# New load order, fillers, output pieces and engine orders in an eight-core macaron kernel

## The chip, the cores and the metric

The kernel runs on all 8 cores of one Trainium2 chip. Its time is the device time of the slowest core in microseconds. Cores 0 to 3 lie on one die and cores 4 to 7 on the other. Engines are named as in the profile: PE is TensorE (PEld its weight loads), DVE VectorE, ACT ScalarE, POOL GpSimd, SP SyncE; a q behind a name is that engine's instruction queue.

## The reference

For x of shape (4, 1024, 128), in float32:

```
x = x + 0.5 * ffn(layernorm(x))
x = x + attention(layernorm(x))
x = x + 0.5 * ffn(layernorm(x))

ffn(x):  h = concat(x, -x);  h = s0 * (h @ sign(k0));  h = 2 relu(h)      # 256 -> 512
         h = s1 * (h @ sign(k1));  h = 2 relu(h)                          # 512 -> 512
         return s2 * (h @ sign(k2))                                       # 512 -> 128
attention(x): q, k, v = x Wq' + bq, x Wk' + bk, x Wv' + bv;  qk = q k'
         theta = 0.5 + 0.2 sigmoid(qk) + 0.15 tanh(qk) + 0.1 relu(qk)
         return (softmax(theta) v) Wo' + bo
```

k0, k1 and k2 are boolean; sign is +1 for true and -1 for false.

## The kernel before, in words

Each core has one half (512 tokens) of one of the four batch entries as its queries, and all 1024 tokens of that entry as keys and values. So it computes the first feed-forward network for 1024 tokens, the attention for its 512 queries, and the second feed-forward network for those 512.

The tokens are taken in groups of 256 (two tiles of 128). Groups 0 to 3 are the 1024 tokens of the first network, 4 and 5 are the 512 of the second. For one group the work is: `transpose_x` on PE (line 855), a copy of the result by ACT (`x_high`, line 366) and the rounding rest by DVE (`x_low`, line 589), so that each product is done once with the high part (HI) and once with the low part (LO). `layer_0` (line 881) makes two banks of 512 columns, (g, 0) and (g, 1), with two matmuls of 256 columns for each part; ACT and DVE make `h1` of them (`hidden_1`, lines 371 and 613). `layer_1` (line 898) has 32 matmuls for a group, `hidden_2` is on lines 376 and 619, and `layer_2` (lines 910 and 916) has 8 or 16. `transpose_ffn` (line 940) turns the result back, and DVE adds it to x (line 625; for group 5 by tile of 128 tokens, line 634). The moments of the layer norm are DVE's too (lines 599 and 606).

The attention has 8 tiles (h, j): half h of the keys, query tile j. `scores` (line 972) makes 512 columns, DVE and ACT make the weights out of relu, two tanh and an exp (lines 669, 409, 414, 680, 687, 418), PE transposes between (line 980) and multiplies with the values (`attend`, line 989).

Before the first group can run, the weights are made. s is widened over the partitions by a small matmul (line 837), DVE derives signs and a centring matrix from it (lines 523 to 536), `raw_weights` (line 542) takes the difference of the two halves of k0 in two instructions, each half of the result goes through one PE product (`centre_weights`, line 843), and ACT (line 343) and DVE (line 548) copy them to `w0`. `middle_weights` expands k1: a quarter on ACT (line 349), a quarter on DVE (line 555), the rest on POOL (line 317).

The order of each engine is written out by hand, as one long list of calls for each engine; every call waits for its inputs on semaphores, and an engine does nothing behind a call that waits. The lists at the top of the file (orders and PSUM banks of the tiles) say which count of a semaphore a call waits for. In PE's calls `free=` is an additional wait ahead of the others and `late=` one behind them; most keep a bank from being overwritten before its readers are done. `keep_warm(n)` (line 995) issues n matmuls of 128 columns on zeros, which nothing reads. There are 27 of these, all ahead of the first `layer_0`.

The loads: SP's queue issues, in this order, s, the first two tiles of x, half of k1, the next two tiles of x, the rest of k1, the last four tiles of x, w, b, bo and k2 (lines 264 to 273). ACT's queue issues k0 (line 339). At the end SP waits for the sum of group 4 and issues the output of tiles 0 and 1 (line 276), then waits for both tiles of group 5 and issues tiles 2 and 3 (line 278), and waits for both outputs.

Of the kernel before, what the change touches and what calls it, by code (L numbers as in the profile page):

```python
# [17 lines left out]
HI, LO = 0, 1  # L18


class Signal:
# [13 lines left out]
WO_BANK = 3  # L35
W_QUERY_BANK = 2
W_VAL_BANK = 0
W0_BANK = {0: 1, 1: 2}
X_BANK = {0: 0, 1: 2, 2: 2, 3: 5, 4: 3, 5: 5}
Z1_BANK = {(0, 0): 1, (0, 1): 0, (1, 0): 3, (1, 1): 4, (2, 0): 3, (2, 1): 1, (3, 0): 0, (3, 1): 5, (4, 0): 5, (4, 1):  # L40
    6, (5, 0): 4, (5, 1): 5}
Z2_BANK = {(0, 0): 1, (0, 1): 4, (1, 0): 3, (1, 1): 6, (2, 0): 6, (2, 1): 3, (3, 0): 5, (3, 1): 2, (4, 0): 3, (4, 1):
    0, (5, 0): 6, (5, 1): 4}
Y_BANK = {0: 5, 1: 2, 2: 0, 3: 5, 4: 3}
FFN_BANK = {0: 0, 1: 0, 2: 0, 3: 5, 4: 3}
Y_TILE_BANK = (6, 0)
# [18 lines left out]
LAYER_0 = [(0, 0), (0, 1), (1, 1), (1, 0), (3, 1), (2, 0), (2, 1), (3, 0), (4, 0), (4, 1), (5, 0), (5, 1)]  # L65
LAYER_1 = [(1, 0), (0, 0), (1, 1), (0, 1), (2, 0), (2, 1), (3, 0), (3, 1), (4, 0), (4, 1), (5, 0), (5, 1)]
LAYER_2 = [1, 0, 2, 3, 4]
TRANSPOSE_X = [0, 1, 2, 3, 4, 5]
TRANSPOSE_FFN = [1, 0, 2, 3, 4]
TRANSPOSE_KEYS = [1, 0, 2, 3]  # L70
QUERIES = [1, 0]
SCORES = [(0, 2), (0, 1), (0, 0), (0, 3), (1, 0), (1, 1), (1, 2), (1, 3)]
TRANSPOSE_THETA = [(0, 2), (0, 0), (0, 1), (1, 0), (1, 1), (1, 2), (0, 3), (1, 3)]
ATTEND = [(0, 2), (0, 1), (0, 0), (1, 1), (1, 0), (1, 2), (0, 3), (1, 3)]
X_HI = [0, 1, 3, 2, 4, 5]
H1_HI = [(0, 0), (0, 1), (1, 0), (1, 1), (3, 1), (2, 0), (2, 1), (3, 0), (4, 0), (4, 1), (5, 0), (5, 1)]
# [12 lines left out]
H2_LO = [(1, 0), (0, 0), (1, 1), (0, 1), (2, 0), (2, 1), (3, 0), (3, 1), (4, 1), (4, 0), (5, 0), (5, 1)]
# [4 lines left out]
RELU_MAX = [(0, 2), (0, 1), (0, 0), (0, 3), (1, 0), (1, 1), (1, 2), (1, 3)]  # L94
MAXIMUM_STEP = [0, 2, 1, 3]
SHIFT_ADD = [(0, 2), (0, 1), (0, 0), (1, 0), (1, 1), (1, 2), (0, 3), (1, 3)]
ADD_TANH_FULL = [(0, 2), (0, 1), (0, 0), (1, 0), (1, 1), (1, 2), (0, 3), (1, 3)]
JOIN_HALVES = [1, 0, 2, 3]
RECIPROCAL_SUM = [1, 0, 2, 3]
ATTENTION_OUT = [1, 0, 2, 3]  # L100
TOKEN_FACTOR = [3, 2, 0, 1, 4, 5]
RECIPROCAL_STD = [1, 0, 2, 3]


def macaron_kernel(nc, x, w, b, bo, k0, k1, k2, s, out):
    CHUNKS, CH, D = x.shape
    F1, F2 = k0.shape[1], k1.shape[1]
# [10 lines left out]
    out_d = out.rearrange("(p j) d -> p j d", j=NJ)  # L118
# [9 lines left out]
    with ExitStack() as ctx:  # L128
# [9 lines left out]
        x_sb = sb("x_sb", [P, ALL, D])  # L138
# [1056 lines left out]
```

## Time and profile before

| | us |
|---|---|
| median of 3 runs (lowest, highest) | 73.48 (73.45, 73.54) |
| the profiled execution's own time | 72.73 |
| its span, first to last instruction, slowest core (core 2) | 70.9 |
| spans of the 8 cores | 69.4 to 70.9 |
| PE busy on core 2 | 66.9 (94%) |
| DVE, ACT, POOL busy | 51.5, 38.8, 13.3 |

The span is what one core's instructions cover; the execution's own time is 1.83 us above the longest span. A busy PE means that some matmul is in its pipeline; since the ends of matmuls are modelled, the starts and the counts tell more about its pace than the busy time does. In the chain of waits each piece is the work that held up the next one.

### The profile page before, as it was taken

To read this page: it belongs to the slowest core of one execution; us is meant where nothing else is said; L and a number is where in the kernel's file an instruction comes from. 1 tells how busy PE (TensorE), PEld (TensorE's weight loads), DVE (VectorE), ACT (ScalarE), POOL (GpSimd) and SP (SyncE) were. 2 spreads that over 40 slices of the span, in tenths; PEclk is the share of its full clock that TensorE was granted. 3 is DMA by queue.
4 is the path that set the end of the run, shared out by engine and by line. 5 is a ranking of instruction groups with operands and counts; after the bars stand their busy time and mean duration, and the time that the engine had idled before them with its cause. 6 is when DMAs were issued, how large, how long until landed. Compare 5 with 4: busy or idle time off the path is not lost.

```text
span 70.9 us, 1543 instructions; the slowest of 8 cores (69.4 to 70.9 us)
## 1 busy us (share of the span) xinstructions
PE 66.9 (94%) x496; PEld 60.6 (85%) x496; DVE 51.5 (73%) x158; ACT 38.8 (55%) x87; POOL 13.3 (19%) x37
## 2 busy tenths in 40 slices
PE   4998999999999999999999999999999999999950
PEld 4876999999999999998546758969999998999940
DVE  2385289979627588876899999999995548386360
ACT  3335484064546243358499999998837623543400
POOL 4000450381660025100540000000001400024000
PEclk9999999999999999999999999999999999999998
DMA  0759500000000000000000000000000000000004
GB/s 0 217 84 249 149 4 0 0 14 0 0 0 0 0 0 9 0 0 0 0 0 0 5 0 0 9 0 0 0 0 0 0 9 5 0 0 0 0 6 142
DMA packets 2107, 1.60 MB, mean 23 GB/s; under 512 B 307, under 2 KB 1972, under 8 KB 2100
## 3 DMA queue, kind: packets, MB, share of 16 engines
q1 hardware_dynamic: 1828, 1.38, 7.2%
q10 hardware_dynamic: 272, 0.13, 0.8%
q8 instruction: 4, 0.07, 0.4%
q14 instruction: 3, 0.02, 0.1%
HBM read 1.25 MB, written 0.26 MB: 21 GB/s over the span
## 4 chain that ended last, share of the span: by engine, by line
PE 86%; DMA 7%; SPq 2%; DVE 1%; issue 1%; DVEq 0%
PE bank L898 32%; PE bank L989 10%; PE bank L972 10%; PE bank L881 9%; PE bank L910 7%; DMA x_sb<-x_dram 7%; PE bank L980 5%; PE bank L956 3%; PE bank L855 2%; PE bank L940 2%; PE bank L964 1%; PE bank L947 1%; PE bank L916 1%; DVE x_sb L634 1%; SPq L266 1%
## 5 line engine op out<-in xcount | busy, mean ns | idle before, releaser
L898 PE MATMUL bank<-h,w 128*128 128x256 f32 x192 | 26.2, 284 | 0.0
L898 PEld LDWEIGHTS bank<-h,w 128*128 128x128 f32 x192 | 24.0, 189 | 0.2 <-issue 0.2
L376 ACT ACTIVATE h<-bank 128x512 fp32r<-128x512 f32 x12 | 7.2, 598 | 12.8 <-PE bank L898 12.8
L619 DVE SCALAR_TENSOR_TENSOR h<-bank,h 128x512 fp32r<-128x512 f32 x12 | 8.1, 682 | 3.9 <-ACT h L376 3.9
L613 DVE SCALAR_TENSOR_TENSOR h<-bank,h 128x512 fp32r<-128x512 f32 x12 | 8.1, 684 | 3.8 <-ACT h L371 3.6
L881 PE MATMUL bank<-x_t,w 128*128 128x256 f32 x48 | 9.2, 319 | 0.0
L371 ACT ACTIVATE h<-bank 128x512 fp32r<-128x512 f32 x12 | 7.0, 599 | 3.1 <-PE bank L881 3.0
L989 PE MATMUL bank<-v_ones,p_t 128*128 128x130 f32 x64 | 8.4, 277 | 0.0
L972 PE MATMUL bank<-key_t,query_t 128*128 128x512 f32 x16 | 7.8, 600 | 0.0
L989 PEld LDWEIGHTS bank<-v_ones,p_t 128*128 128x128 f32 x64 | 7.7, 191 | 0.1
L881 PEld LDWEIGHTS bank<-x_t,w 128*128 128x128 f32 x48 | 7.6, 218 | 0.1
L295 POOL TENSOR_TENSOR token_scale<-ffn_mean_var,eps_mhalf 128x2 f32<-128x2 f32 x6 | 1.2, 196 | 30.7 <-DVE ffn_mean_var L606 30.7
L910 PE MATMUL bank<-h,w 128*128 128x256 f32 x40 | 6.8, 288 | 0.0
L680 DVE SCALAR_TENSOR_TENSOR terms<-terms,row_max,tanh_h 128x512 f32<-128x512 f32 x8 | 5.9, 748 | 0.0
L366 ACT ACTIVATE x_t<-bank 128x256 fp32r<-128x256 f32 x6 | 2.2, 384 | 6.4 <-PE bank L855 6.4
L910 PEld LDWEIGHTS bank<-h,w 128*128 128x128 f32 x40 | 5.6, 189 | 0.0
L687 DVE SCALAR_TENSOR_TENSOR terms<-tanh_f,terms 128x512 f32<-128x512 f32 x8 | 5.4, 686 | 0.0
L418 ACT ACTIVATE p_t<-bank 128x512 f32<-128x512 f32 x8 | 4.8, 598 | 1.0 <-PE bank L980 1.0
L589 DVE TENSOR_TENSOR x_t<-bank,x_t 128x256 fp32r<-128x256 f32 x6 | 2.5, 420 | 3.4 <-ACT x_t L366 3.4
L414 ACT ACTIVATE tanh_f<-bank 128x512 f32<-128x512 f32 x8 | 5.0, 622 | 0.0
L409 ACT ACTIVATE tanh_h<-bank 128x512 f32<-128x512 f32 x8 | 4.9, 634 | 0.0
L980 PEld LDWEIGHTS bank<-ident,terms 128*128 128x128 f32 x32 | 3.6, 140 | 1.1 <-issue 0.5
(91 smaller groups left out, 92.3 us busy)
## 6 DMA issues: line engine op xcount, KB each, us to landing
x_sb<-x_dram SPq DMA_DIRECT2D x2, 128.0 KB, 3.7
k_u<-k_dram SPq DMA_DIRECT2D x2, 128.0 KB, 4.0
x_sb<-x_dram SPq DMA_DIRECT2D x1, 256.0 KB, 5.5
w_raw<-w_dram SPq DMA_DIRECT2D x1, 256.0 KB
out_dram<-x_sb SPq DMA_DIRECT2D x2, 128.0 KB, 1.7
k_u<-k_dram ACTq DMA_DIRECT2D x1, 128.0 KB, 2.7
k_u<-k_dram SPq DMA_DIRECT2D x1, 64.0 KB, 4.8
s_row<-s_dram SPq DMA_DIRECT2D x1, 0.0 KB
```

Of the source, the lines that this page charges most:

```text
L371: nc.scalar.activation(out_ap, z, ACT.Relu).then_inc(h1_hi.sem, 1)
L376: nc.scalar.activation(out_ap, z, ACT.Relu).then_inc(h2_hi.sem, 1)
L613: nc.vector.scalar_tensor_tensor(low, z, 0.0, high.bitcast(F32), ALU.max, ALU.subtract).then_inc(h1_lo.sem, 1)
L619: nc.vector.scalar_tensor_tensor(low, z, 0.0, high.bitcast(F32), ALU.max, ALU.subtract).then_inc(h2_lo.sem, 1)
L680: nc.vector.scalar_tensor_tensor(terms[:, h, j, :], terms[:, h, j, :], row_max[:, h, j:j + 1], tanh_h[:, h, j, :], ALU.subtract, ALU.add). ...
L687: nc.vector.scalar_tensor_tensor(terms[:, h, j, :], tanh_f[:, h, j, :], K_TANH / (K_SIGMOID / 2), terms[:, h, j, :], ALU.mult, ALU.add).th ...
L881: last = nc.tensor.matmul(bank[Z1_BANK[g, p]][:, i * PAIR:(i + 1) * PAIR], w0[:, 2 * p + i, :], x_t[:, slot(g), part, :], start=(part == H ...
L898: last = nc.tensor.matmul(bank[Z2_BANK[g, p]][:, i * PAIR:(i + 1) * PAIR], w1[:, t, 2 * p + i, :], h1[:, slot(g), part, t, :], start=(half ...
L910: last = nc.tensor.matmul(bank[Y_BANK[g]][:, 0:PAIR], w2[:, t, :], h2[:, slot(g), part, t, :], start=(t == 0 and part == HI), stop=(t == T ...
L972: nc.tensor.matmul(bank[S_BANK[h, j]][:], query_t[:, j * P:(j + 1) * P], key_t[:, h, :], start=True, stop=True).then_inc(s_ps.sem, 1)
L980: last = nc.tensor.transpose(bank[THETA_BANK[h, j]][:, cols], terms[:, h, j, cols], ident[:])
L989: last = nc.tensor.matmul(bank[ATT_BANK[h, j]][:, 0:VW], p_t[:, h, j, t * P:(t + 1) * P], v_ones[:, h * NJ + t, :], start=(t == 0), stop=( ...
```

## The change

Five things, all in the orders and none in the arithmetic:

- SP's queue begins with the first two tiles of x; b and bo come next, ahead of the first half of k1. s moves to the head of ACT's queue, ahead of k0.
- The fillers: 9 instead of 8 between the small matmul on s and the first transposes, and 4 instead of 6 behind `centre_weights`; 26 in all instead of 27.
- The output leaves in three pieces: tiles 0 and 1 as before, tile 2 from ACT's queue as soon as DVE has finished it, tile 3 from SP's queue.
- Every engine's order and nearly every PSUM bank is another one. In the first stage PE does both parts of `layer_0(0, 0)` before it transposes group 1, and transposes group 3 before group 2; ACT does `middle_weights` behind `x_high(1)`; DVE puts `ffn_moments(0)` between the two `raw_weights`, and `magnitudes` ahead of the first `hidden_1`.
- In the attention, query tiles 1 and 0 come first instead of 2, 1 and 0, and the last tile is (1, 2) instead of (1, 3).

The core of the diff:

```diff
         def _(sp):
-            sp.dma_start(s_row[:], s.rearrange("(a i) -> a i", a=1)).then_inc(s_in, 16)
             sp.dma_start(x_sb[:, 0:2, :], x_d[0][:, 0:2, :]).then_inc(x_in[0], 16)
+            sp.dma_start(b_col[:], b.rearrange("p (i a) -> p i a", a=1)).then_inc(w_in, 16)
+            sp.dma_start(bo_row[:], bo.rearrange("(a d) -> a d", a=1)).then_inc(w_in, 16)
             sp.dma_start(k1_u8[:, 0:2, :], k1_rows[:, 0:2, :]).then_inc(k1_in[0], 16)
             sp.dma_start(x_sb[:, 2:4, :], x_d[0][:, 2:4, :]).then_inc(x_in[1], 16)
             sp.dma_start(k1_u8[:, 2:T1, :], k1_rows[:, 2:T1, :]).then_inc(k1_in[1], 16)
             sp.dma_start(x_sb[:, 4:8, :], x_d[1]).then_inc(x_in[2], 16)
             sp.dma_start(w_raw[:], w.rearrange("i e d -> e i d")).then_inc(w_in, 16)
-            sp.dma_start(b_col[:], b.rearrange("p (i a) -> p i a", a=1)).then_inc(w_in, 16)
-            sp.dma_start(bo_row[:], bo.rearrange("(a d) -> a d", a=1)).then_inc(w_in, 16)
             sp.dma_start(k2_u8[:], k2.rearrange("(p t) d -> p t d", p=P)).then_inc(k2_in, 16)
...
-            sp.wait_ge(last_res_done.sem, 2)
-            sp.dma_start(out_d[:, 2:4, :], x_sb[:, 2:4, :]).then_inc(out_done, 16)
-            sp.wait_ge(out_done, 2 * 16)
+            sp.wait_ge(*last_res_done[1])
+            sp.dma_start(out_d[:, 3:4, :], x_sb[:, 3:4, :]).then_inc(out_done, 16)
+            sp.wait_ge(out_done, 3 * 16)
...
         def _(act):
+            act.dma_start(s_row[:], s.rearrange("(a i) -> a i", a=1)).then_inc(s_in, 16)
             act.dma_start(k0_u8[:], k0.rearrange("(a p) f -> p a f", p=P)).then_inc(k0_in, 16)
...
             x_high(0)
             first_weights(0)
+            x_high(1)
             middle_weights()
-            x_high(1)
             hidden_1(0, 0)
             hidden_1(0, 1)
+            x_high(3)
             hidden_1(1, 0)
-            x_high(3)
             x_high(2)
             hidden_1(1, 1)
...
             ffn_out(4)
+            act.wait_ge(*last_res_done[0])
+            act.dma_start(out_d[:, 2:3, :], x_sb[:, 2:3, :]).then_inc(out_done, 16)
...
             centring_matrix()
             raw_weights(0)
+            ffn_moments(0)
             raw_weights(1)
-            ffn_moments(0)
+            ffn_statistics(0)
             x_low(0)
             first_weights(1)
+            ffn_moments(1)
+            x_low(1)
             middle_weights()
-            x_low(1)
+            magnitudes()
+            ffn_statistics(1)
             hidden_1(0, 0)
+            hidden_1(0, 1)
             ffn_moments(2)
-            magnitudes()
-            hidden_1(1, 0)
...
             widen_scales()
-            keep_warm(8)
+            keep_warm(9)
             transpose_x(0, free=s_copied[0])
             keep_warm(3)
             centre_weights(0)
             centre_weights(1)
-            keep_warm(6)
+            keep_warm(4)
             layer_0(0, 0, HI, free=w0_by_act[0])
-            transpose_x(1, free=w0_by_dve[1])
+            layer_0(0, 0, LO)
+            transpose_x(1, late=w0_by_dve[1])
             layer_0(0, 1, HI, free=x_lo[0])
-            layer_0(0, 0, LO)
             layer_0(0, 1, LO)
             layer_0(1, 0, HI)
-            layer_0(1, 1, HI)
+            layer_0(1, 1, HI, late=x_lo[1])
             layer_0(1, 1, LO)
+            transpose_x(3)
             layer_0(1, 0, LO)
-            transpose_x(2, free=x_lo[1])
-            transpose_x(3)
-            layer_1(0, 0, 0, HI, late=h1_lo[0, 0])
+            transpose_x(2)
+            layer_1(0, 0, 0, HI)
+            layer_0(3, 1, HI, free=h1_lo[0, 0])
             layer_1(0, 0, 0, LO)
-            layer_1(1, 1, 0, HI)
-            layer_1(1, 1, 0, LO)
-            layer_1(1, 0, 0, HI, late=h1_lo[1, 0])
-            layer_0(3, 1, HI, late=x_lo[3])
+            layer_1(0, 0, 1, HI)
+            layer_1(0, 1, 0, HI, late=x_lo[3])
+            layer_1(0, 1, 0, LO)
+            layer_1(1, 1, 0, HI, late=h1_lo[0, 1])
...
             layer_0(5, 1, LO)
-            layer_1(4, 1, 1, LO)
-            layer_1(5, 1, 0, HI, late=h1_lo[5, 0])
+            layer_2(4, 0, HI, late=h2_lo[4, 0])
+            layer_1(5, 1, 0, HI, free=both_done[3])
+            layer_1(5, 0, 0, HI, late=h1_lo[5, 0])
             layer_1(5, 0, 0, LO)
             layer_1(5, 0, 1, HI)
+            layer_1(5, 1, 0, LO)
             layer_1(5, 0, 1, LO)
-            layer_1(5, 1, 0, LO)
             layer_1(5, 1, 1, HI)
+            layer_2(4, 0, LO)
             layer_1(5, 1, 1, LO)
-            layer_2(4, 0, HI, late=h2_lo[4, 0])
-            layer_2(4, 0, LO)
             layer_2(4, 1, HI)
             layer_2(4, 1, LO)
             layer_2_by_token(0, free=h2_lo[5, 0])
```

## Rows read from the trace of the kernel before

**Rows 1.** Spans and mean granted TensorE clock of two cores

```profile
core 2: 70.9 us, clock 0.995
...
core 4: 69.4 us, clock 1.000
```

**Rows 2.** Busy time by stretch on core 2: PE, PEld, DVE, ACT, POOL, clock, DMA

```profile
8.00:67.00 59.00, 59.00 (x447) 53.64 (x446) 46.80 (x138) 35.67 (x82) 12.52 (x28) 1.00 0.01 3
40.00:48.00 8.00, 8.00 (x51) 5.86 (x49) 8.00 (x21) 7.78 (x20) 0.00 (x0) 1.00 0.01 3
```

**Rows 3.** Chain of waits of core 2: start, us, what

```profile
1.98 4.72 DMA x_sb<-x_dram
...
7.50 2.29 PE bank L881 x14
...
61.69 3.79 PE bank L898 x32
```

**Rows 4.** Chain of waits of core 4 in the first stage

```profile
6.47 1.75 PE bank L881 x14
```

**Rows 5.** Timeline of core 2, first 13 us: PE

```profile
2.67 1.03 PE L995 MATMUL bank<-zeros 128*128 128x128 bf16 x8
...
3.79 0.28 PEld L855 LDWEIGHTS bank<-ident,x_sb 128*128 128x128 f32 x2 [0.36 <-issue]
...
6.84 0.66 PE L855 MATMUL bank<-ident,x_sb 128*128 128x128 f32 x2 [0.30 <-DMA x_sb<-x_dram]
...
9.98 2.68 PE L898 MATMUL bank<-h,w 128*128 128x256 f32 x20
```

**Rows 6.** What SP's and ACT's queues issue on core 2; issue of k0 to landing

```profile
0.72 0.41 ACTq L339 DMA_DIRECT2D k_u<-k_dram  x1
0.73 0.33 SPq L264 DMA_DIRECT2D s_row<-s_dram  x1
1.11 0.36 SPq L265 DMA_DIRECT2D x_sb<-x_dram  x1
...
3.88 0.50 SPq L271 DMA_DIRECT2D b_col<-b_dram  x1
...
k_u<-k_dram ACTq DMA_DIRECT2D x1, 128.0 KB, 2.7
```

**Rows 7.** Timeline of core 2: the raw weights on DVE

```profile
3.58 0.75 DVE L542 TENSOR_TENSOR w_raw<-k_u 128x256 fp32r<-128x256 uint8 x2
```

**Rows 8.** Timeline of core 4, first stage: PE's second transposes, ACT and DVE

```profile
5.41 0.54 DVE L555 TENSOR_SCALAR w<-k_u,sign_2n 128x512 fp32r<-128x512 uint8 x1
...
6.02 0.45 PE L855 MATMUL bank<-ident,x_sb 128*128 128x128 f32 x2
...
6.93 0.43 DVE L589 TENSOR_TENSOR x_t<-bank,x_t 128x256 fp32r<-128x256 f32 x1 [0.99 <-ACT x_t L366]
```

**Rows 9.** Timeline of core 4 from 8 to 11 us: DVE back to back, and PE

```profile
8.22 0.48 DVE L599 BATCH_NORM_STATS2 ffn_stats<-x_sb 128x6 f32<-128x128 f32 x2
8.46 2.68 PE L898 MATMUL bank<-h,w 128*128 128x256 f32 x20
8.62 0.14 DVE L561 TENSOR_TENSOR mag<-s_col,sign_both 128x2 f32<-128x2 f32 x1
...
9.12 0.68 DVE L613 SCALAR_TENSOR_TENSOR h<-bank,h 128x512 fp32r<-128x512 f32 x1
9.72 0.24 DVE L606 BATCH_NORM_AGGREGATE ffn_mean_var<-ffn_stats 128x2 f32<-128x6 f32 x2
9.87 0.52 DVE L570 TENSOR_REDUCE w_sum<-w_raw 128x3 f32<-128x384 f32 x1
```

**Rows 10.** The end of core 2: timeline, and the last wait of SP's queue

```profile
68.16 0.65 DVE L634 SCALAR_TENSOR_TENSOR x_sb<-bank,token_scale,x_sb 128x128 f32<-128x128 f32 x2
68.83 0.34 SPq L278 DMA_DIRECT2D out_dram<-x_sb  x1
...
SPq L128 <- DMA out_dram<-x_sb: 1.4, 1, 1.4
```

More of the change, by code:

```diff
@@ L1023, in _ @@
+            layer_0(3, 1, LO)
+            layer_0(3, 0, HI, late=h1_lo[1, 1])
+            layer_1(0, 0, 1, LO)
+            layer_0(2, 0, HI, late=x_lo[2])
+            layer_0(2, 0, LO)
             layer_1(1, 0, 0, HI, late=h1_lo[1, 0])
-            layer_0(3, 1, HI, late=x_lo[3])
-            layer_1(1, 1, 1, HI)
+            layer_0(3, 0, LO)
             layer_1(1, 0, 0, LO)
             layer_1(1, 0, 1, HI)
+            layer_0(2, 1, HI, late=h1_lo[2, 0])
             layer_1(1, 0, 1, LO)
-            layer_0(3, 1, LO)
@@ L1030, in _ @@
[L1030 to L1035 removed]
+            layer_1(1, 1, 0, LO)
+            layer_1(1, 1, 1, HI)
             layer_1(1, 1, 1, LO)
[L1037 to L1040 removed]
+            layer_2(1, 0, HI, free=h1_lo[3, 1])
@@ L1041, in _ @@
             layer_2(1, 0, LO)
+            layer_2(0, 0, HI, late=h2_lo[1, 0])
             layer_0(2, 1, LO)
[L1043 to L1052 removed]
+            layer_2(1, 1, HI)
@@ L1115, in _ @@
+            transpose_x(4, late=p_done[0, 3])
             attend(0, 3, free=both_done[1])
-            layer_0(4, 0, HI, free=both_done[2])
+            transpose_theta(1, 2, free=tanh_h_done[1, 2])
+            layer_0(4, 0, HI, free=both_done[0])
             layer_0(4, 0, LO)
-            layer_0(4, 1, HI, late=p_done[1, 3])
+            layer_0(4, 1, HI, late=x_lo[4])
             layer_0(4, 1, LO)
-            attend(1, 3, late=half_0_saved[3])
-            layer_1(4, 0, 0, HI, free=x_lo[4])
+            attend(1, 2, free=p_done[1, 2])
@@ L1122, in _ @@
+            layer_1(4, 0, 0, HI, free=half_0_saved[2])
             layer_1(4, 0, 0, LO)
-            layer_1(4, 1, 0, HI, late=both_done[3])
-            transpose_x(5, free=h1_lo[4, 0])
+            layer_1(4, 0, 1, HI)
+            layer_1(4, 0, 1, LO)
+            layer_1(4, 1, 0, HI, late=both_done[2])
+            transpose_x(5, free=h1_lo[4, 1])
             layer_1(4, 1, 0, LO)
-            layer_1(4, 0, 1, HI)
-            layer_0(5, 0, HI, free=tanh_f_done[1, 3])
+            layer_1(4, 1, 1, HI)
```

388 lines of the change are left out of this document (185 added, 203 removed).

## The prediction

> **What bounds the kernel now.** I read the spans of the cores first, then the busy time by stretch, then the chain of waits of the slowest and of the fastest core, then the timeline of the first 11 us on both. The cores differ by 1.5 us [rows 1], and the time is that of the slowest. From 8 to 67 us PE has no idle time [rows 2], and its 32 matmuls of 256 columns in a row take 3.79 us, 0.118 each, which is 2.4 GHz [rows 3]. So two thirds of the way the end is set by PE's work alone, and that work does not change. What differs between cores is when the dense part begins: the first `layer_1` starts at 9.98 us on core 2 [rows 5] and at 8.46 on core 4 [rows 9], 1.52 apart, as the spans are. What can move the time is therefore the first 10 us, a new wait in the middle, and the end behind PE.
>
> In the first stage core 2 is late twice. Its group 1 of x lands 4.72 us after the issue at 1.98, so that PE can transpose it only at 6.84, where core 4 does so at 6.02 [rows 3, 5, 8]. Then 14 matmuls of `layer_0` take 2.29 us on core 2 against 1.75 on core 4 [rows 3, 4]: 0.164 and 0.125 each, where 0.118 is the full pace and 256 columns at 1.2 GHz would take 0.213. Core 2 thus does part of these at the lower level, although its granted clock is 0.995 over the span [rows 1]. From 6.84 to the first `layer_1` core 2 takes 3.14, core 4 takes 2.44 from its 6.02.
>
> **Fillers and x first.** On core 2 PE stands idle for 0.36 ahead of the transposes of group 0, which begin at 3.79 instead of about 3.5 [rows 5]. Behind the change x is issued at 0.73, not 1.11 [rows 6], and lands some 0.38 earlier; a ninth filler (0.107: 128 columns at 1.2 GHz) ends at 3.60, so the transposes start there with no hole. In itself this gains nothing: the raw weights and the centring come behind it. k0 is issued 0.38 later, behind s on ACT's queue (s takes 0.33 there if it takes what it took on SP's [rows 6]). `raw_weights` began at 3.58 behind the centring matrix [rows 7]; it would now begin between 3.58 and 3.9. Between its halves stand the moments of group 0, a pitch of 0.40 (8.22 to 8.62 in [rows 9]), so the second centring product starts at about 4.85 to 5.2 instead of 4.9: 0 to 0.3 of a new hole behind the three fillers. I take `layer_0(0, 0)` as unchanged in time, from -0.1 to +0.3. Two fillers fewer behind it cost and gain nothing, as PE waits for `w0` there.
>
> **The clock.** This is what the missing hole may bring. Core 4, which had no such hole, does its 14 matmuls at almost the full pace; core 2, with 0.36 of hole, does most of its own at half [rows 4, 5]. If PE is busy without a hole and is granted the upper level earlier, the stage is limited by other things (below). If the hole only moves behind the centring, the level rises as late as now. The Trainium skill (TensorE: Matmul & The Clock Gate, Part 1) says that the gate follows how busy PE has lately been and decides at moments that don't start with the kernel, so the same kernel can rise early or late. By that rule the better fillers help some cores in some runs and never all; the two cores here agree with it.
>
> **Group 1 of x.** It leaves SP's queue behind x (0.36), b (0.50), bo (about s's 0.33) and half of k1, not behind s, x and the same half of k1 [rows 6]: with 0.05 between issues the issue moves from 1.98 to about 2.5. What the queue loses is bounded by 0.5 (landing follows issue) and by 0 (the traffic of all loads held the landing: 4.72 us passed, where k0, issued first, took 2.7 [rows 6]). Both ends are possible; as most of the 4.72 is not the queue's, I take half, +0.25: the transposes of group 1 start at 7.09 on core 2. PE's own chain would be ready at 6.3 (full pace) to 7.0 (half), the low part of `layer_0(0, 0)` now done by then (2 matmuls, 0.24 or 0.43), so the load still decides.
>
> The Trainium skill (DMA: Bandwidth & Descriptors, Specifications) calls for at least 512 B in a transfer, with a read-modify-write below. b is 128 pieces of 12 B, and they now stand ahead of k1 and group 1. By that rule the delay is the 0.5 or more; no row here prices them in that place.
>
> **From there to `layer_1`.** With the new order DVE has more ahead of the first low part of `h1`. From the transposes to the start of `x_low(1)`: 6.02 to 6.93 on core 4, 0.91 [rows 8]. Then, by pitches of [rows 8, 9]: `x_low` 0.35, `middle_weights` 0.47 (0.54 less the overlap that neighbours show), `magnitudes` 0.50 (8.62 to 9.12), statistics 0.15 (9.72 to 9.87), two `hidden_1` of 0.60 (9.12 to 9.72), moments 0.40, and `x_low(3)` until its end 0.43: 3.50. PE may start `layer_1(0, 1)` only then (`late=x_lo[3]`), and has 14 matmuls of the dense part in front of it, 1.65. So the dense part in effect starts 0.91 + 3.50 - 1.65 = 2.76 behind the transposes of group 1 at full pace: 9.85, or 0.13 before the 9.98 of now. At the lower level until 8.8 PE itself is the limit: I count 3.0, the present 3.14 less part of the two matmuls that are done before: 10.09, or +0.11. ACT's `middle_weights` now follows `x_high(1)`, where it was hidden in the wait for x, and puts the first `hidden_1` 0.8 later; it is hidden now by the same DVE chain.
>
> **The middle.** DVE is full and ACT nearly so from 40 to 48 us [rows 2]. Between the new calls I followed, with pitches of 0.48 for ACT's and 0.65 for DVE's 512 columns, which tile each PE call waits for: tiles come in the order in which PE asks for them, with waits of 0.1 or less, and the last tile's softmax (1, 2) lies beside `transpose_x(4)` and `attend(0, 3)`. I take 0. The bounds are -0.3 (PE's small gaps there go) and +0.4 (one tile comes late by most of an ACT or DVE operation, and PE, with all behind it in order, waits).
>
> **The end.** PE's last products and DVE's last two sums stay as they are. `layer_2(4)` is partly moved ahead of the last `layer_1`, which leaves 18 matmuls and transposes, some 1.8 us, between it and the product that needs the last `h2`; relu, rest and latencies need 1.6. The last issue is at 68.83, takes 0.34, and SP then waits 1.4 for the landing [rows 10]. The last piece is now 64 KB instead of 128, in pieces of 512 B. The other 64 KB go 0.3 earlier from ACT, beside it. Bounds: 0 (all is latency) and -0.3; I take -0.1.
>
> **The sum.** With an earlier clock: -0.13 and -0.1, -0.23. Of the profiled 72.73 (70.9 of span and 1.83 around) this makes 72.50; the median of the runs is 73.48, 0.75 above, so other executions lose more in the same places, and I set the same difference against it: **73.25**. A measurement here tells 0.2%, 0.15 us, from no change.
>
> **The rivals.**
> - **The hole only moves.** k0 lands later and the second centring product waits; the clock rises as late as now. +0.11 - 0.1: 73.5. For it: k0's issue is 0.38 later and the moments now stand between the two halves [rows 6, 7]. Against: k0 landed at 3.4 (0.72 + 2.7, [rows 6]), 0.2 before its first use. Chance 0.22.
> - **Group 1 of x comes late**, and the time is longer. With the full 0.5 of the queue the dense part starts at 7.34 + 2.76 = 10.1 (+0.12) at full pace, +0.36 at the lower one; with 0.3 more for the small pieces of b and a wait for group 3's x, which PE now transposes before `layer_0(1, 0)` is finished, +0.4 to +0.7: 73.8 to 74.1. It decides from a landing some 0.4 later than now. For it: the issue is later for certain, and the slowest cores are those with late loads [rows 1, 3]. Chance 0.30.
> - **A large gain.** The executions behind the median of 73.48 lose 0.75 more than the profiled one; if that is a level that rises later still, because PE stood idle at 3.5 and again before 6.84 [rows 5], the new fillers and the low part done earlier take both holes away: -0.7, 72.8. Chance 0.15.
> - The forecast itself, -0.1 to -0.45: chance 0.33.
>
> **The numbers.** Faster by over 0.2%: the forecast's 0.33, less a little at its edge, and the large gain's 0.15, together 0.46. Slower: the late load's 0.30, less its small cases, and an edge of the first rival, 0.31. The same: 0.23. The range holds the large gain and the late load up to +0.4: 72.75 to 73.9.
>
> **What would show it.** In the changed trace: PE's transposes of group 0 at 3.6 on all cores, with no idle time ahead; `centre_weights` without a hole or with one (the first rival); the pace of the 14 matmuls of `layer_0`, 1.7 us or 2.3; the landing of group 1 of x; the start of `layer_1` on the slowest core, 9.85 against 9.98; PE still with no idle time from 10 to 67 us; the last wait of SP 0.1 shorter. The forecast is wrong if the slowest core's group 1 lands after 7.2, if PE waits in the attention for more than 0.3 in all, or if PE's time from `layer_1` to the end is not that of before.

## The result, and the profile after

The changed kernel is slower. Its median is 74.89 us (74.47 to 75.13, 6 runs) against 73.51 for the kernel before beside it (72.67 to 74.10, 6 runs); the ratio is 1.0215, with an interval of 1.0168 to 1.0262. A repeat gave 1.0225 (1.0141 to 1.0309). The profiled execution took 75.13 us, 1.83 above its longest span, 73.3. Forecast were 73.25 and a range of 72.75 to 73.9. The ratios and the means of spans leave out executions in which a die ran at a lower clock and also those at full clock that took over 1.5% more than the fastest of the same kernel, which falls unevenly (10 of 24 of before beside e2, none of e2's 10), so "all" gives the ratio of mean times over every execution at full clock.

For the changed kernel "all" is 1.019, and 1.0177 (1.0105 to 1.025) in the repeat: the loss is clear either way, at about 2%.

| | before | after |
|---|---|---|
| spans of the 8 cores in the profiled execution | 69.4 to 70.9 | 70.5 to 73.3 |
| span, mean over cores and executions | 70.6 | 71.9 |
| span of the slowest core, mean over executions | 71.4 | 73.1 |
| landing of k0, 8 cores | 2.93 to 3.55 | 3.47 to 5.26 |
| start of the first `layer_1`, 8 cores | 8.46 to 9.98 | 8.96 to 12.13 |
| mean of these starts | 9.23 | 10.08 |
| from there to the end of the span, mean of 8 | 61.15 | 61.60 |

The last two rows split the loss of a mean core in this execution: 0.85 ahead of the first `layer_1`, where the dense part begins, and 0.45 behind it. First the spans of the changed kernel, to be held against [rows 1]:

```profile
core 0: 70.5 us, clock 0.993
core 1: 73.3 us, clock 1.000
...
core 6: 72.9 us, clock 1.000
```

Cores 0 and 7 lie within the spans of before, the other six above them, and cores 1 and 6 far above. The granted clock of these two reads 1.000 over the span, and yet their first 12 us have the pace of 1.2 GHz, as the rows below show: this column does not tell the level of the first stage, the distance from matmul to matmul does. The chain of waits of core 1, to be held against [rows 3, 4], has in its first 9 us (start, us, what):

```profile
0.74 0.49 ACTq L338
...
1.26 4.01 DMA k_u<-k_dram
...
5.63 0.48 DVE ffn_stats L602 x2
6.11 0.34 DVE w_raw L545
...
6.58 0.55 PE bank L846
...
8.97 2.22 PE bank L884 x10
```

The last thing to come is not x, as it was, but k0: 4.01 us from the issue to the landing at 5.26. ACT's queue first issued s (line 338, 0.49), so k0 left at 1.26 instead of 0.72 [rows 6]; that is 0.5 of a delay of 2.2 on this core, whose k0 landed at 3.06 before. Then the new order of DVE is seen: between the two raw weights stand the moments of group 0. `layer_0` takes 0.222 for each matmul (2.22 for 10), which is the lower level, where core 2 of before had 0.164 and core 4 0.125. Now PE's timeline on the same core; lines have moved by 3, so line 858 is `transpose_x`, 998 the fillers, 846 `centre_weights`, 884 `layer_0` and 901 `layer_1`:

```profile
3.61 0.63 PE L858 MATMUL bank<-ident,x_sb 128*128 128x128 f32 x2
4.03 0.53 PE L998 MATMUL bank<-zeros 128*128 128x128 bf16 x3
5.86 0.55 PE L846 MATMUL bank<-w_raw,centring 128*128 128x256 f32 x1 [1.30 <-DVE w_raw L545]
6.58 0.55 PE L846 MATMUL bank<-w_raw,centring 128*128 128x256 f32 x1 [0.17 <-DVE w_raw L545]
6.94 0.65 PE L998 MATMUL bank<-zeros 128*128 128x128 bf16 x4
7.34 1.20 PE L884 MATMUL bank<-x_t,w 128*128 128x256 f32 x4
8.35 0.63 PE L858 MATMUL bank<-ident,x_sb 128*128 128x128 f32 x2
...
12.13 0.75 PE L901 MATMUL bank<-h,w 128*128 128x256 f32 x4
```

and the same on core 0:

```profile
3.60 0.63 PE L858 MATMUL bank<-ident,x_sb 128*128 128x128 f32 x2
4.03 0.53 PE L998 MATMUL bank<-zeros 128*128 128x128 bf16 x3
4.32 0.90 PE L846 MATMUL bank<-w_raw,centring 128*128 128x256 f32 x2
5.06 0.40 PE L998 MATMUL bank<-zeros 128*128 128x128 bf16 x4
5.34 0.71 PE L884 MATMUL bank<-x_t,w 128*128 128x256 f32 x4
5.89 0.38 PE L858 MATMUL bank<-ident,x_sb 128*128 128x128 f32 x2
...
8.96 0.72 PE L901 MATMUL bank<-h,w 128*128 128x256 f32 x4
```

The transposes of group 0 start at 3.60 on both, with no idle time ahead: the hole of [rows 5] is gone. It has come back behind the three fillers, as 1.30 and 0.17 on core 1. What follows differs twice. `layer_0` begins at 7.34 instead of 5.34, 2.00 later; and from there to `layer_1` core 1 takes 4.79, core 0 3.62, 1.17 more. The four matmuls of line 884 stand 1.01 ahead of the next transpose on core 1 and 0.55 on core 0: one runs at 1.2 GHz, the other at 2.4. By the pitch of its matmuls (the distance between starts, 0.12 or 0.21 for 256 columns) core 0 reaches the upper level at 5.1, core 1 only at 12.3 and core 6 at 11.9; before, all eight had it between 5.3 and 8.8. So core 1 is 3.2 us behind core 0 at the first `layer_1`: 2.0 of it are there when `layer_0` begins, by the wait for k0, and 1.2 come in the matmuls behind, which run at the lower level. 2.8 of it stay to the end of the span.

DVE on core 1 shows the wait itself and the work that stands between the two halves:

```profile
5.29 0.43 DVE L545 TENSOR_TENSOR w_raw<-k_u 128x256 fp32r<-128x256 uint8 x1 [1.62 <-DMA k_u<-k_dram]
5.63 0.48 DVE L602 BATCH_NORM_STATS2 ffn_stats<-x_sb 128x6 f32<-128x128 f32 x2
6.03 0.41 DVE L545 TENSOR_TENSOR w_raw<-k_u 128x256 fp32r<-128x256 uint8 x1
```

Lastly the dense part, core 1 from 40 to 48 us (columns as in [rows 2]):

```profile
40.00:48.00 8.00, 8.00 (x42) 5.03 (x41) 7.84 (x18) 7.55 (x17) 0.00 (x0) 1.00 0.00 1
```

PE still counts as busy all the time, and DVE and ACT have some idle time where DVE had none. That does not show that it keeps its pace: from the first `scores` to the first `layer_0` of group 4 every core now takes 20.49, where every core took 20.11. Two pairs of starts show it (line 972 and 975 are `scores`, 881 and 884 `layer_0`), on core 2 of before:

```profile
33.98 0.61 PE L972 MATMUL bank<-key_t,query_t 128*128 128x512 f32 x1
...
54.09 0.36 PE L881 MATMUL bank<-x_t,w 128*128 128x256 f32 x1
```

and on core 1 of the changed kernel:

```profile
36.32 0.60 PE L975 MATMUL bank<-key_t,query_t 128*128 128x512 f32 x1
...
56.81 0.36 PE L884 MATMUL bank<-x_t,w 128*128 128x256 f32 x1
```

The busy time hides waits shorter than a matmul's modelled length. They can be seen on core 0 where pieces of equal work stand behind one another:

```profile
39.96 0.61 PE L959 MATMUL bank<-w_val,key_t 128*128 128x128 f32 x4
40.40 1.02 PE L975 MATMUL bank<-key_t,query_t 128*128 128x512 f32 x2
41.26 0.60 PE L983 MATMUL bank<-ident,terms 128*128 128x128 f32 x4
41.70 1.02 PE L975 MATMUL bank<-key_t,query_t 128*128 128x512 f32 x2
42.64 0.63 PE L983 MATMUL bank<-ident,terms 128*128 128x128 f32 x4
```

Two matmuls of 512 columns take 0.86 from start to next start (40.40 to 41.26) and 0.94 the second time (41.70 to 42.64): 0.08 lost, in a row that shows no idle time. The stretch behind, from `layer_0` of group 4 to the start of the last matmul, became shorter, 13.98 to 13.77. The one ahead, from the first `layer_1` to the first `scores`, became longer on the mean core, 24.12 to 24.45.

### The profile page after: what moved, and what is told of

It is laid out like the page before. It is cut to its first block, busy times and chain, and to the rows that moved or that the text cites. A ratio compares the mean times of both kernels' runs of the same rounds, so it can differ in the third digit from the quotient of the medians.

```text
span 73.3 us, 1541 instructions; the slowest of 8 cores (70.5 to 73.3 us)
## 1 busy us (share of the span) xinstructions
PE 68.4 (93%) x495; PEld 61.7 (84%) x495; DVE 51.7 (70%) x158; ACT 39.0 (53%) x87; POOL 13.4 (18%) x37
## 3 DMA queue, kind: packets, MB, share of 16 engines
q1 hardware_dynamic: 1826, 1.31, 6.3%
HBM read 1.25 MB, written 0.26 MB: 21 GB/s over the span
## 4 chain that ended last, share of the span: by engine, by line
PE 86%; DMA 5%; DVE 2%; issue 1%; ACTq 1%; DVEq 0%
PE bank L901 31%; PE bank L884 10%; PE bank L992 10%; PE bank L975 10%; PE bank L913 7%; DMA k_u<-k_dram 5%; PE bank L983 5%; PE bank L959 3%; PE bank L858 2%; PE bank L943 2%; PE bank L967 1%; PE bank L919 1%; PE bank L950 1%; DVE x_sb L637 1%; PE bank L846 1%
## 5 line engine op out<-in xcount | busy, mean ns | idle before, releaser
L884 PE MATMUL bank<-x_t,w 128*128 128x256 f32 x48 | 10.1, 342 | 0.0
L884 PEld LDWEIGHTS bank<-x_t,w 128*128 128x128 f32 x48 | 8.3, 235 | 0.0
L983 PE MATMUL bank<-ident,terms 128*128 128x128 f32 x32 | 4.7, 274 | 0.0
```

The lines of the kernel that those rows point to most:

```text
L884: last = nc.tensor.matmul(bank[Z1_BANK[g, p]][:, i * PAIR:(i + 1) * PAIR], w0[:, 2 * p + i, :], x_t[:, slot(g), part, :], start=(part == H ...
L983: last = nc.tensor.transpose(bank[THETA_BANK[h, j]][:, cols], terms[:, h, j, cols], ident[:])
```

## The experiments

Means of spans are over the eight cores and the executions of a kernel. On every chip used the kernel before had 70.53 to 70.63, its slowest core 71.3 to 71.6. A difference of two mean spans is uncertain by about 0.2. Ratios are to the kernel before on the same chip.

### Loads or orders

**e1**: the changed kernel with the loads of before, that is without the first four changes of the diff (s and k0 back, b and bo behind w). **e2**: the opposite, the kernel before with the new loads only.

> The changed kernel with the loads of before (s and x on SP, k0 alone on ACT, b and bo behind w), all else new. Theory 'k0 late': k0 lands by 3.6 us on every core, PE's wait ahead of centre_weights (1.5 us on the slowest core) goes, and the time falls from 74.9 to about 73.9. What is left above 73.5 (0.4 to 0.7) is the orders' part. Theory 'orders alone': the loads don't matter and the time stays at 74.7 or more.

> The kernel before with the new order of loads alone. Theory 'k0 late': on one or two of the eight cores k0 lands after 4.5 us, the first matmul of layer_0 starts that much later there, and the time is 74.3 to 74.7 (+0.8 to +1.2). Theory 'orders alone': 73.5.

| | ratio | all | mean span | slowest core |
|---|---|---|---|---|
| before | | | 70.63 | 71.45 |
| changed | 1.0215 | 1.019 | 71.93 | 73.07 |
| e1, new orders alone | 1.0095 (1.0043 to 1.0147) | 1.0046 (0.9992 to 1.01) | 71.40 | 72.09 |
| e2, new loads alone | 1.0094 (1.0055 to 1.0133) | 1.0019 (0.9978 to 1.0061) | 70.91 | 72.06 |

Both parts are needed for the loss of 2%. From the changed kernel to e1 the old loads give back 0.53 of the mean span and 0.98 of the slowest; what is left to before, 0.77 and 0.64, is the orders'. The orders' loss in the mean span is clear (0.66, give or take 0.2, over all executions). That the new loads cost time in the orders of before is not shown: over all executions e2 is 0.12 above before in the mean span, give or take 0.22. In e1 k0 lands at 2.84 to 3.74, and PE goes through `centre_weights` without a wait; its core 6, whose group 1 of x landed latest (7.06), shows:

```profile
4.52 0.89 PE L846 MATMUL bank<-w_raw,centring 128*128 128x256 f32 x2
...
7.10 0.44 PE L858 MATMUL bank<-ident,x_sb 128*128 128x128 f32 x2 [0.36 <-DMA x_sb<-x_dram]
```

In e2 k0 landed at 3.57 to 4.02 in the profiled execution, on no core after the 4.5 that the theory wanted, though its loads are those of the changed kernel; so its lateness differs from one execution to the next. One core still had its first `layer_1` at 10.96, but by its group 1 of x, which landed at 7.02.

### Which load holds k0

**e3**: the changed kernel with b and bo back behind w, x at the head of SP's queue and s on ACT's.

```diff
             sp.dma_start(x_sb[:, 0:2, :], x_d[0][:, 0:2, :]).then_inc(x_in[0], 16)
-            sp.dma_start(b_col[:], ...)
-            sp.dma_start(bo_row[:], ...)
...
             sp.dma_start(w_raw[:], w.rearrange("i e d -> e i d")).then_inc(w_in, 16)
+            sp.dma_start(b_col[:], ...)
+            sp.dma_start(bo_row[:], ...)
```

> The changed kernel with b and bo behind w again; x still leads SP's queue and s and k0 share ACT's. If the 128 pieces of 12 B of b hold up k0 on the shared DMA engines, k0 lands by 3.9 on every core and the time is 73.9 to 74.2. If it is x's lead and s ahead of k0 that delay k0, k0 still lands late on some core and the time stays within 0.2 of 74.9.

1.0296 (1.0181 to 1.0411), all 1.0229: slower still, by 0.56 in the mean span (72.49), which neither side of the expectation had. k0 landed at 4.06 to 5.70, late on all eight cores (mean 4.90, where the changed kernel has 3.96 and the kernel before 3.19). Core 4's timeline:

```profile
4.03 0.53 PE L998 MATMUL bank<-zeros 128*128 128x128 bf16 x3
6.00 0.55 PE L846 MATMUL bank<-w_raw,centring 128*128 128x256 f32 x1 [1.44 <-DVE w_raw L545]
```

Without b and bo the first half of k1 (128 KB) is issued right behind x, at 1.16 and so ahead of k0 at 1.23, where the changed kernel issues it at 2.0 to 2.1. So the small loads do not delay k0; by keeping k1 off it they help it.

**e5**: the kernel before with x and s swapped on SP's queue; k0 stays the first and only load of ACT's.

```diff
-            sp.dma_start(s_row[:], s.rearrange("(a i) -> a i", a=1)).then_inc(s_in, 16)
             sp.dma_start(x_sb[:, 0:2, :], x_d[0][:, 0:2, :]).then_inc(x_in[0], 16)
+            sp.dma_start(s_row[:], s.rearrange("(a i) -> a i", a=1)).then_inc(s_in, 16)
```

> The kernel before with x ahead of s on SP's queue; k0 stays alone on ACT's, b and bo stay last. If s ahead of k0 on ACT's queue is what made k0 late, k0 lands here by 3.5 us on all cores as before, s's matmul moves from 2.15 to about 2.55, the centring and with it centre_weights by 0.3 to 0.4, and the time is 0.1 to 0.3 above before. If x's lead itself holds up k0 on the shared DMA engines, k0 lands after 4 us on some core and the time is 0.5 or more above.

1.0065 (1.0012 to 1.0118), all 1.0007, mean span 71.33. k0's issue has not moved, and its DMA takes 3.3 on the slowest core instead of the 2.7 of [rows 6]:

```profile
k_u<-k_dram ACTq DMA_DIRECT2D x1, 128.0 KB, 3.3
```

Its mean landing is 3.73 instead of 3.19, where the other kernels with the old loads had 3.2 to 3.4. So x alone, issued 0.4 earlier on the other queue, costs k0 0.3 to 0.5: what SP's queue issues ahead of or beside k0 counts nearly as much as the 0.5 by which its own issue moved on ACT's. But no core of e5 had k0 after 4.03. (The longer time of this kernel is mostly another wait: s now lands behind x, and the transposes, which wait for the widened scales, start at 4.6 to 5.3.) The Trainium skill (DMA: Bandwidth & Descriptors, Queues, rings and completion order) says that both queues have their rings on the same 16 DMA engines, which take packets from them in turn, and that a transfer's completion is written only behind every earlier write of its engine, across queues. By that rule a load on one queue can delay the completion of one on the other; e3 and e5 agree.

The traces also tell how k0 is late, since they name the queue of each packet (q1 is SP's, q10 ACT's), though not its engine. Of ACT's 274 packets on core 1 of the changed kernel, 223 ran before 3.5 us, and these ran from 3.5 to 5.3:

```profile
q1 hardware_dynamic: 245, 0.23, 54.6%
q10 hardware_dynamic: 51, 0.02, 9.3%
```

On core 0 q10 has none in this stretch. On the late cores of e17, with the window to 5.5, it has 11 to 68, on the others and on every core of before none. So a late k0 is not a slow transfer as a whole: most of its packets are done by 3.3, and the rest, 4 to 25% of them, come 1 to 2 us behind.

**e6**: the kernel before with b and bo directly behind x, s first and k0 alone on ACT's queue.

```diff
             sp.dma_start(x_sb[:, 0:2, :], x_d[0][:, 0:2, :]).then_inc(x_in[0], 16)
+            sp.dma_start(b_col[:], ...)
+            sp.dma_start(bo_row[:], ...)
...
-            sp.dma_start(b_col[:], ...)
-            sp.dma_start(bo_row[:], ...)
```

> The kernel before with b and bo directly behind x on SP's queue, s still first, k0 alone on ACT's. It prices the 128 small pieces of b ahead of k1 and of group 1 of x. By the prediction's rival the landing of group 1 moves by 0.25 to 0.5 or more and the time by +0.2 to +0.5; by what e3 showed (the time rose when b moved back) b there holds k1 away from k0 and x, and the time is that of before or 0.2 less.

0.9993 (0.992 to 1.0067), all 0.9987, mean span 70.50. The 128 pieces of 12 B ahead of k1 and of group 1 of x cost no time that can be measured. Group 1 was issued 0.7 to 0.8 later and landed 0.35 later on the mean core (6.29 for 5.95). The Trainium skill (DMA: Bandwidth & Descriptors, Specifications) names 512 B as the least size of a transfer for full rate, and by that rule the prediction put the delay of group 1 at 0.5 or more; the measured 0.35 is less than the move of the issue alone.

### The output

**e4**: the kernel before with the output in three pieces as in the diff.

> The kernel before with the output in three pieces on two queues alone. By the sum of the prediction 0.1 us faster (73.4), bounds 0 and -0.3; the wait of SP for the landing falls from 1.4 to 1.3. A rival: the piece on ACT's queue costs the end as much as it gives, 73.5 or 0.1 above.

0.9994 (0.9928 to 1.006), all 0.9968, mean span 70.59 against 70.63. This interval is too wide for the 0.1 that was forecast. The traces can tell it: from the start of the last matmul to the end of the span the seven profiled executions with the output in two pieces take 2.96 on the mean core, the twelve with three pieces 2.88. In the changed kernel the landings are 1.7 for tile 2 and 1.8 for tiles 0 and 1, half the bytes in nearly the same time:

```profile
out_dram<-x_sb SPq DMA_DIRECT2D x1, 128.0 KB, 1.8
...
out_dram<-x_sb ACTq DMA_DIRECT2D x1, 64.0 KB, 1.7
```

### Where the orders lose

Three edits, each made on e1 alone.

**e7**, DVE's and ACT's order in the first stage:

```diff
             raw_weights(0)
-            ffn_moments(0)
             raw_weights(1)
+            ffn_moments(0)
             ffn_statistics(0)
             x_low(0)
             first_weights(1)
+            middle_weights()
             ffn_moments(1)
             x_low(1)
-            middle_weights()
-            magnitudes()
-            ffn_statistics(1)
             hidden_1(0, 0)
             hidden_1(0, 1)
+            magnitudes()
+            ffn_statistics(1)
...
-            x_high(1)
             middle_weights()
+            x_high(1)
             hidden_1(0, 0)
```

> The changed kernel with the loads of before, and in the first stage DVE's two raw_weights together, DVE's middle_weights ahead of x_low(1) and its magnitudes and statistics(1) behind hidden_1(0, 1), and ACT's middle_weights ahead of x_high(1). If DVE's chain from group 1's transposes to the low part of h1 holds up the start of the dense part, layer_1 starts 0.3 to 0.6 sooner behind these transposes than in e1, and the time is 0.3 to 0.5 below e1. If PE's clock and the loads alone set the start, it is within 0.1 of e1.

**e8**, a free bank for one tile of the attention, so that its transposes wait for no reader:

```diff
-THETA_BANK = {(0, 0): 1, ...
+THETA_BANK = {(0, 0): 7, ...
...
-            transpose_theta(0, 0, late=p_done[0, 1])
+            transpose_theta(0, 0)
             scores(1, 2, late=value_done[0])
-            values(2, late=p_done[0, 0])
+            values(2, late=p_done[0, 1])
```

> The changed kernel with the loads of before, and the transposed tile (0, 0) of the attention in bank 7, which nothing uses by then, so that PE no longer waits for the exp of (0, 1) before it, nor for that of (0, 0) before values(2). From the first scores to the second network PE took 20.1 us before and 20.5 behind the change. If these two waits are the cause, the stretch falls by 0.15 to 0.3; if DVE and ACT as such are the limit, PE waits at the next tile instead and it stays at 20.5.

**e9**, a free bank for the transposes of group 3, so that `layer_1(0, 1)` no longer waits for `x_low(3)`:

```diff
-X_BANK = {0: 0, 1: 2, 2: 5, 3: 4, ...
+X_BANK = {0: 0, 1: 2, 2: 5, 3: 7, ...
...
-            layer_1(0, 1, 0, HI, late=x_lo[3])
+            layer_1(0, 1, 0, HI)
```

> The changed kernel with the loads of before, and the transposes of group 3 in bank 7, which is free by then, so that PE no longer waits for x_low(3) ahead of layer_1(0, 1). The prediction had this wait as the end of DVE's chain. If it sets the pace, the mean span over all cores falls by 0.2 to 0.4 against e1's 71.4, on cores with the upper clock first. If the product only waits for the low part of h1 of (0, 0), which DVE makes before, it falls by 0.1 or less.

| on top of e1 (71.40) | ratio to before | all | mean span | gained |
|---|---|---|---|---|
| e7 | 1.0049 (0.9984 to 1.0114) | 1.0008 | 70.93 | 0.47 |
| e8 | 1.0036 (0.9988 to 1.0084) | 1.0005 | 71.09 | 0.31 |
| e9 | 1.0062 (1.0012 to 1.0111) | 1.0027 | 71.10 | 0.30 |

Each gain is uncertain by about 0.2. e8 shortens the stretch from `scores` to `layer_0` of group 4 from 20.49 to 20.36 on all cores, 0.13 of its 0.31. e7 and e9 act ahead of it: from the first `layer_1` to the first `scores` the mean core of e1 takes 24.48, of e7 24.22, of e9 24.36 and of before 24.12. The rest is not found in one place.

**e10**: e1 with e7, e8 and e9 together. **e12**: e10 with b and bo directly behind x.

> The changed kernel with the loads of before and all three mends of its orders: the first stage of e7 (mean span over all cores -0.47 against e1), bank 7 for tile (0, 0) of e8 (-0.31) and bank 7 for group 3 of e9. If the three are separate costs they add up: mean span 70.4 to 70.6, equal to before (70.6), or below it by the 0.2 that the second network gains. If they are one cost seen three times, it stays at 70.9 and the time 0.3 above before.

> e10 with b and bo directly behind x on SP's queue, s still first and k0 alone on ACT's, as in e6, which measured no change against before. Expected within 0.15 of e10 in the mean span; more than that below it would say that b keeps the traffic of k1 off k0 and x here as it does when x leads.

e10 has 0.99 (0.9855 to 0.9945), e12 0.9902 (0.985 to 0.9955), both on one chip. The mean span of e10 is 70.59, that of the kernel before 70.58 (70.75 and 70.61 over all executions): the three edits together take back all or nearly all of the orders' loss of 0.8. Its core 1 shows it, by its span:

```profile
core 1: 69.7 us, clock 0.997
```

and from PE's timeline, where the first `layer_1` stands:

```profile
8.68 0.48 PE L901 MATMUL bank<-h,w 128*128 128x256 f32 x2
```

From there to the end 61.0 are left, where core 0 of the changed kernel needs 61.5 (70.5 less 8.96). The means of the eight cores say the same: 61.13 in e10, 61.60 in the changed kernel, 61.15 in before; and from the first `layer_1` to the first `scores` e10 takes 24.15. The 1% is no gain of the kernel: with all ten executions of e10 and all 25 of before its ratio is 0.9989 (0.9918 to 1.0059), and e12's 0.9972 (0.9912 to 1.0032). The kernel nearest to e10, e14 below, had no gain on another chip either.

### The clock

**e13**: the changed kernel with 8 instead of 3 fillers ahead of `centre_weights`. k0 stays late; PE is busy for most of the wait.

```diff
             transpose_x(0, free=s_copied[0])
-            keep_warm(3)
+            keep_warm(8)
             centre_weights(0)
```

> The changed kernel, its loads and all, with 8 instead of 3 fillers between the transposes of group 0 and centre_weights. They end at about 4.9 us, so PE has no hole there unless k0 lands after 4.4, and on cores with k0 at 3.5 centre_weights comes 0.5 later. If the clock is a large part of the loss, cores whose k0 lands between 3.6 and 4.5 reach the upper level before 8 us, and the mean span stays at 71.9 or falls in spite of the 0.5; the slowest core, with k0 after 4.7, still loses. If k0's landing alone makes the loss, the mean span rises by 0.2 to 0.5.

1.0115 (1.0064 to 1.0167), all 1.0056, mean span 71.30 against 71.93 for the changed kernel, slowest core 72.24 against 73.07. So about half of the whole loss in the mean span goes away with work that nothing reads. Two of its cores have a late k0 (4.77 and 4.75), and they part (PE's timeline on each, with its heading):

```profile
core 2 of [0, 1, 2, 3, 4, 5, 6, 7], span 71.0 us
...
4.04 0.81 PE L998 MATMUL bank<-zeros 128*128 128x128 bf16 x8
5.37 0.36 PE L846 MATMUL bank<-w_raw,centring 128*128 128x256 f32 x1 [0.53 <-DVE w_raw L545]
...
9.63 0.73 PE L901 MATMUL bank<-h,w 128*128 128x256 f32 x4
...
core 7 of [0, 1, 2, 3, 4, 5, 6, 7], span 72.2 us
...
4.03 1.06 PE L998 MATMUL bank<-zeros 128*128 128x128 bf16 x8
5.35 0.55 PE L846 MATMUL bank<-w_raw,centring 128*128 128x256 f32 x1 [0.25 <-DVE w_raw L545]
...
10.94 0.73 PE L901 MATMUL bank<-h,w 128*128 128x256 f32 x4
```

Core 2 reached the upper level within the fillers (its eight take 0.81, core 7's 1.06), core 7 only at 10.2. With the same k0 and `centre_weights` within 0.02, `layer_1` starts 1.31 apart, and of that 1.1 to 1.2 are left at the end of the spans. That is the clock's price in this stage, with the load taken out of it, on one pair of cores. The Trainium skill (TensorE: Matmul & The Clock Gate, Part 1) says that the lower level is the default and that lasting work releases it, at moments that don't start with the kernel; the two cores, with the same work up to there and unequal levels, agree.

The same on the kernel before. **e11** and its repeat **e16** have 12 fillers ahead of the first transposes instead of 8; **e15** has 10 behind `centre_weights` instead of 6; **e14** is e10 with 12 instead of 9 ahead.

```diff
             widen_scales()
-            keep_warm(8)
+            keep_warm(12)
```

> The kernel before with 12 instead of 8 fillers ahead of the transposes of group 0, so that these start at 3.93 and PE stands idle before them only where x lands later. Theory 'the hole keeps the clock down': layer_0 is done at the upper level on more of the eight cores, the cores that begin the dense part after 10.5 go, and the time is 0.1 to 0.4 below before. Theory 'fillers only take time': the 0.43 of fillers delays the cores that had x early, the mean span rises by 0.1 to 0.3 and the time is the same or 0.2 above.

> The kernel of e11 again. If the fillers ahead of the first transposes keep TensorE's clock up, the mean span over all cores is 70.1 to 70.3 again, 0.3 to 0.4 below before, and the ratio 0.985 to 0.995. If e11 was a lucky draw of three, as e14's missing gain says, the mean span is 70.5 to 70.7 and the ratio within 0.5% of 1.

> The kernel before with the same four additional fillers as in e11, but behind centre_weights (10 instead of 6). If it is the place that counts, PE still stands idle ahead of the transposes of group 0, the clock rises as in before, and the fillers delay layer_0 by up to 0.3: the mean span is 70.6 to 70.9, the ratio 1.00 to 1.005. If only their number counts, it gains like e11: 70.2, 0.985.

> e10 with 12 instead of 9 fillers ahead of the transposes of group 0. e11 gained 0.37 in the mean span over before and 1.5% in time. If the clock gains here as much, the mean span is 70.2 to 70.3 and the time 72.5 to 72.8, ratio 0.98 to 0.985, as e11. If e10's orders leave DVE's chain as the limit of the first stage, the earlier clock brings half of it, ratio 0.985 to 0.99.

| | ratio | all | mean span | slowest core |
|---|---|---|---|---|
| e11 | 0.9852 (0.9792 to 0.9912) | 0.9885 (0.9789 to 0.9981) | 70.21 | 70.83 |
| e16, the same kernel | 0.9988 (0.9943 to 1.0033) | 0.9935 (0.9883 to 0.9987) | 70.34 | 71.29 |
| e15 | 0.9997 (0.9943 to 1.0051) | 0.998 (0.9923 to 1.0037) | 70.63 | 71.53 |
| e14 | 1.0016 (0.9953 to 1.0078) | 0.9983 (0.9925 to 1.0041) | 70.64 | 71.66 |

With 12 fillers ahead all cores of e11 reach the full pace between 5.0 and 7.4 us, and the mean core gains 0.37, in e16 0.24. The first time of 1.5% did not come again; over all executions both runs show a gain, of 1.1% and 0.6%. In the profiled execution of e16 the time is set by a core whose x is late, which no filler helps; core 4:

```profile
4.89 0.66 PE L855 MATMUL bank<-ident,x_sb 128*128 128x128 f32 x2 [0.76 <-DMA x_sb<-x_dram]
```

Four fillers more behind `centre_weights` gain nothing (e15; its `layer_0` starts at 6.09 on the mean core, not at 5.65): the place counts, not the number. In e14, on top of e10, no gain can be measured.

**e17** is the changed kernel once more.

> The changed kernel as it is, beside the runs of before on this chip. Mean span 71.8 to 72.0 against 70.6, ratio 1.02, k0 on at least one core after 4.5 us. If the chip made the difference, the ratio is below 1.015, and the parts measured on other chips (e1 +0.8 of the mean span for the orders, +0.5 for the loads) don't add up to it.

1.0225 (1.0141 to 1.0309), all 1.0177, mean span 71.87. k0 lands at 4.95 to 5.55 on four of the eight cores, and their `layer_1` starts at 12.41, 11.79, 10.83 and 11.05. On the other four (3.49 to 3.84) it starts at 9.5 to 10.0. So which cores are hit changes from execution to execution: two of eight in the changed kernel's first profile, four here, two in e13, none in e2.

## Why the prediction was wrong, point by point

- **What bounds the kernel.** Held: what differs between cores is when the dense part begins (8.96 on the core with 70.5, 12.13 on the one with 73.3), and most of the slowest core's loss lies there.
- **Fillers and x first.** The transposes of group 0 start at 3.60 to 3.92 on all cores with no idle time ahead, as forecast, and this in itself gained nothing. **The step that failed stands in the same paragraph**: `raw_weights` "between 3.58 and 3.9", and `layer_0(0, 0)` "unchanged in time, from -0.1 to +0.3". The bound took k0's delay to be its delay in issue, 0.38, on a landing at 3.4. Measured: landing up to 5.26, `raw_weights` at 5.29, `layer_0` at 7.34 on core 1 against 5.76 on core 2 of before, +1.6; +0.4 on the mean core. For group 1 of x the prediction did ask what the traffic of all loads does to a landing; for k0 it did not, though k0 was moved from ahead of x to behind it. e3 and e5 show that this traffic moves k0's landing. It is the larger share on the late cores (1.7 of 2.2 on core 1), not on the mean core (0.2 of 0.8, in e17 0.65 of 1.2; the rest is the later issue). The slack of 0.2 was also that of core 2 alone: on core 0 of before k0 landed at 3.55, 0.03 ahead of its first use.
- **The clock.** The dependence was right (the level follows what PE did ahead of it), the direction was not. The prediction had the missing hole raise the level earlier, or at worst "as late as now". It rose at 11.9 and 12.3 on the two slowest cores, 3.1 us or more later than on any core of before, for +1.2; e13 shows this price by itself, 1.3 at the first `layer_1`.
- **Group 1 of x.** +0.25 was forecast for its landing, with bounds of 0 and 0.5; the mean of eight cores went from 5.95 to 6.10, +0.15. It did not decide on the slowest cores, where it had landed (6.27) 2 us before PE could use it (8.35).
- **From there to `layer_1`.** Forecast: nothing lost at full pace or 0.11 at the lower one. Measured on the mean core: 2.87 before, 3.08 now, +0.2, and another +0.3 from the first `layer_1` to the first `scores`, a stretch that the prediction took as unchanged. The new order of DVE and ACT costs 0.47 here (e7) and the wait of `layer_1(0, 1)` for `x_low(3)` 0.30 (e9). The prediction had the second as the end of its DVE chain and held that PE's work ahead of it covered all but 2.76, and the first as hidden by the same chain.
- **The middle.** Taken as 0, between -0.3 and +0.4; measured +0.38 on every core between `scores` and `layer_0` of group 4, at the edge of its bounds, less 0.2 behind. e8 gives 0.13 of it back with one bank. The forecast's "waits of 0.1 or less" may each have been right; their number was not counted.
- **The end.** -0.1 was forecast; the traces show -0.08, and the last wait of SP's queue fell from 1.4 to 1.3 as forecast. e4's time alone could not tell this from 0.
- **The rivals.** "The hole only moves" named the place, the cause and both rows for it, and priced them at +0.01: the term was mis-sized, by the landing and by the clock behind it. "Group 1 of x comes late" had the sign but the wrong transfer; its wait for group 3's x shows on core 0 alone, as 0.31, and its small pieces of b are refuted by e6 and, with the opposite sign, by e3.

What stays open: why the last packets of k0 come late on one core and not on its neighbour in the same execution; where in the dense part most of e9's 0.30 and the larger share of e8's 0.31 are regained; and why the new loads cost less, or nothing, in the orders of before (e2).

## What to carry to other kernels

Price a moved load by all that shares its DMA engines at that time and by the worst of the cores, not by its place on its own queue, and ask how much slack its first reader had on every core: here 0.03 to 0.64 us. A wait of PE ahead of the dense part can be paid twice, once as itself and once in the clock of the work behind it (2.0 and 1.2 us on core 1), so put fillers where a load may be late. And a share of 100% busy on PE does not mean that a new order costs nothing: compare the length of whole stretches, and count the many small waits for banks.

## What was not expected of the hardware

- Two small loads between x and k1 (b in 128 pieces of 12 B, and bo) made a load on the other queue land earlier, by 0.5 to 1.0 us on the mean core (k0 at 3.96 in after, 4.39 in e17 and 3.86 in e13 with them, 4.90 in e3 without).
- A load of 128 KB issued at 1.25 to 1.30 landed anywhere from 3.5 to 5.6 us in one kernel (after, e17), while x, issued ahead of it on the other queue, landed at 2.8 to 3.1 on all cores. Where it was late, 11 to 68 of its queue's some 274 packets were, and the others were not.
- With the load equally late, the level of TensorE's clock made 1.3 us at the first `layer_1` and 1.1 to 1.2 of 72 at the end (cores 2 and 7 of e13).
- The granted clock of a whole span, and that of its first stretches, reads 1.00 on a core whose matmuls go at the pace of 1.2 GHz until 12.3 us (core 1 of after).
